# Inverse norms by ln and exp on ScalarE with one Newton step on GpSimd, an fp32 output projection, and a new instruction order

**Profiler page.** One profiled execution on the slowest core, in us unless ns is written; L12 is line 12 of the kernel. 1 busy time (PEld: TensorE's weight loads), 2 busy tenths in 40 slices (PEclk: granted clock), 3 DMA queues, 4 the chain that ended last, 5 costly groups with the idle time before them and its releaser, 6 DMA issues. The chain is left out here.

```text
span 414.4 us, 10901 instructions; the slowest of 8 cores (411.0 to 414.4 us)
## 1 busy us (share of the span) xinstructions
PE 359.4 (87%) x3883; PEld 292.6 (71%) x3883; DVE 352.7 (85%) x900; ACT 318.1 (77%) x971; POOL 262.1 (63%) x269
## 2 busy tenths in 40 slices
PE   3666899978989989999999889999989899969965
PEld 1345787767767767888976678977778677857854
DVE  2698879997978998978899998999999968995553
ACT  1463569879899679979777688978899898779831
POOL 1577698868666669754224865857878756857300
PEclk9986579999999999999999999999999999999997
DMA  7900013030010031020001020012101201102000
GB/s 153 320 20 0 2 31 78 11 79 19 8 42 1 2 78 28 2 52 3 2 1 40 0 54 2 2 27 54 27 2 40 52 3 26 27 2 67 2 13 25
DMA packets 9046, 14.45 MB, mean 35 GB/s; under 512 B 1312, under 2 KB 4000, under 8 KB 8992
## 3 DMA queue, kind: packets, MB, share of 16 engines
q1 hardware_dynamic: 8992, 13.75, 13.5%
HBM read 5.36 MB, written 0.52 MB: 14 GB/s over the span
## 5 line engine op out<-in xcount | busy, mean ns | idle before, releaser
L2893 POOL TENSOR_TENSOR T<-T,SIN 128x512 f32<-128x512 f32 x64 | 82.0, 1290 | 33.6 <-DVE SIN L1304 26.3
L2314 ACT ACTIVATE P<-PS,MX 128x128 f32<-128x128 f32 x256 | 93.0, 413 | 6.2 <-DVE MX L1341 5.4
L2910 POOL TENSOR_TENSOR P<-P,RI 128x512 f32<-128x512 f32 x64 | 66.6, 1047 | 25.5 <-DVE RI L1347 25.4
L2900 POOL TENSOR_TENSOR T<-T,RN 128x512 f32<-128x512 f32 x64 | 65.8, 1046 | 20.5 <-DVE RN L1335 19.8
L2314 ACT ACTIVATION_READ_ACCUMULATOR P<-PS,MX 128x1 f32 x256 | 63.5, 251 | 0.0
L1341 DVE TENSOR_REDUCE MX<-PS 128x4 f32<-128x512 f32 x64 | 43.2, 681 | 8.5 <-PE PS L506 8.2
L462 PE MATMUL PS<-WH,YH 128*128 128x512 f32 x96 | 45.4, 473 | 5.5 <-POOL WL L2872 1.8
L1286 DVE TENSOR_REDUCE SS<-SQ 128x8 f32<-128x512 f32 x64 | 42.2, 674 | 6.2 <-ACT SQ L2282 6.1
L2282 ACT ACTIVATE SQ<-PS 128x512 f32<-128x512 f32 x64 | 39.7, 641 | 7.2 <-PE PS L464 6.5
L1294 DVE TENSOR_TENSOR T<-PS,TAB 128x512 f32<-128x512 f32 x64 | 43.1, 679 | 1.6 <-ACT SQ L2282 0.8
L2321 ACT COPY PT<-PS 128x512 f32<-128x512 f32 x64 | 39.6, 649 | 6.0 <-PE PS L516 5.8
(11 more groups left out here) (143 smaller groups left out, 925.3 us busy)
## 6 DMA issues: line engine op xcount, KB each, us to landing
VP<-VP SPq DMA_DIRECT2D x60, 128.0 KB, 2.4
ROWS<-in_table_dram SPq DMA_DIRECT2D x2, 512.0 KB, 8.1
ROWS<-in_L_ffn_wqkv_dram SPq DMA_DIRECT2D x3, 256.0 KB, 7.3
ROWS<-in_L_ffn_wqkv_dram SPq DMA_DIRECT2D x1, 768.0 KB, 10.5
ROWS<-in_w_dram SPq DMA_DIRECT2D x1, 682.0 KB, 9.5
X<-in_L_attn_x_dram SPq DMA_DIRECT2D x4, 128.0 KB, 3.9
ROWS<-in_wo_dram SPq DMA_DIRECT2D x1, 512.0 KB, 7.7
out_dram<-X SPq DMA_DIRECT2D x4, 128.0 KB, 1.9
```

What stands on the lines that cost most here:

```text
L2314: ins = act.activation(P[:, g, p, :], PS[:, b, 128 * p:128 * p + 128], ACT.Exp, bias=MX[:, g, p:p + 1], accum_out=SM[:, g, p:p + 1])
L2893: pool.tensor_tensor(T1[:, k, :], T1[:, k, :], SIN[:, x, :], ALU.add).then_inc(added[x], 1)
L2900: pool.tensor_tensor(heads, heads, RN[:, t % 2, i, HEADS * x:HEADS * x + HEADS].unsqueeze(2).broadcast_to([128, HEADS, DH]), ALU.mult).the ...
L2910: pool.tensor_tensor(P[:, g], P[:, g], RI[:, g, :].unsqueeze(2).broadcast_to([128, NPAIR, 128]), ALU.mult).then_inc(p_scaled, 1)
```

**Old kernel.**

| what | value |
|---|---|
| median of 3 runs | 416.11 us (415.76 to 416.48) |
| the profiled execution: its own time | 416.17 us |
| its span on the slowest core | 414.4 us (the 8 cores: 411.0 to 414.4) |
| VectorE: the ten instructions of `root`, 16 turns | 58.6 us busy (lines 1319 to 1335) |
| ScalarE: 20 table loads | 25.7 us, 1283 ns each |
| ScalarE: copies of `o` as high parts (line 2326) | 19.8 us |
| GpSimd: smallest product, 128x2 (line 2919) | 195 ns |
| TensorE busy between 40 and 400 us of the span | 328.6 of 360 us |
| TensorE busy in the first 40 us, and in the last 14 us | 23.6 us, 7.3 us |
| granted TensorE clock, slowest core, mean | 0.960 |

**Computes.**

```python
def _layer(x, wqkv, qs, ksc, wo, lg, lb, w1, b1, w2, b2):       # 8 heads of 64, window 64
    h = shift_token(x)
    q, k, v = split(h @ wqkv)                                   # 128 -> 3 x 512
    q = q / clip(norm(q, axis=-1), 1e-12) * qs                  # per row and head
    k = k / clip(norm(k, axis=-1), 1e-12) * ksc
    q, k = rotary_xpos(q, k)
    o = local_attention(q, k, v)
    x = x + o @ wo                                              # 512 -> 128
    h = layernorm(shift_token(x)) * lg + lb
    a, g = split(h @ w1 + b1)                                   # 128 -> 2 x 341
    return x + (a * gelu(g)) @ w2 + b2

x = x + 0.5 * ffn(layernorm(x))          # ffn is two such layers
x = x + attention(layernorm(x))          # causal, over all 1024 rows
x = x + 0.5 * ffn(layernorm(x))
```

**Change tried.**

- `root` is gone. VectorE only clamps the sums of squares (one instruction a turn); ScalarE takes the logarithm and then exp(-0.5 x) of it; GpSimd refines the result in one Newton step of four small instructions.
- ScalarE's tables are loaded by hand, 24 loads in the program: 12 of a set that holds both exp and ln, and 12 of the set with gelu.
- `o` and `wo` stay whole in fp32: ScalarE's copy remains, VectorE's subtraction of the high part and the splitting of `wo` at the start are gone, and the projection is 4 fp32 matmuls a turn in place of 12 in fp32r.
- The order of instructions on every engine, of the DMA loads and of the users of the PSUM banks is another one.

```diff
-ROOT = 10
-CUBIC = 1.25, 0.375, 1.875
+NEWTON = 4
...
-            sp.dma_start(raw_wo, a["wo"]).then_inc(wo_in, 16)
+            sp.dma_start(WO[:].rearrange("p l n m -> p (l n m)"), a["wo"]).then_inc(wo_in, 16)
...
         def wo(t):
...
             for p in range(NPAIR):
-                pe.matmul(to, WOH[:, l, p, :], OTH[:, p, :], start=(p == 0), stop=False)
-                pe.matmul(to, WOL[:, l, p, :], OTH[:, p, :], start=False, stop=False)
-                ins = pe.matmul(to, WOH[:, l, p, :], OTL[:, p, :], start=False, stop=(p == NPAIR - 1))
+                ins = pe.matmul(to, WO[:, l, p, :], OT[:, p, :], start=(p == 0), stop=(p == NPAIR - 1))
...
         def sum_squares(t, i, x):
-            on.wait_ge(normed, ROOT * (t - 2) + 1)
+            on.wait_ge(normed, NEWTON * (t - 1))
...
-        def root(t, k):
...
+        def clamp_norms(t):
+            ss = SS[:, t % 2].rearrange("p i h -> p (i h)")
+            for x in (Q, K):
+                on.wait_ge(summed[x], TPC * (t + 1))
+            dve.tensor_scalar(ss, ss, 1e-24, None, ALU.max).then_inc(clamped, 1)
...
-        def rest_of_o(t, i):
-            on.wait_ge(o_hi, TPC * t + i + 1)
-            dve.tensor_tensor(OTL[:, :, 128 * i:128 * i + 128],
-                              PS[:, BANK[f"O{i}", t], :].rearrange("p (n k) -> p n k", n=NPAIR),
-                              OTH[:, :, 128 * i:128 * i + 128].bitcast(F32), ALU.subtract).then_inc(o_copied, 1)
...
+        def exp_and_ln_tables():
+            act.preload_act_table_set("natural_log_exp_and_others")
+
+        def gelu_tables():
+            act.preload_act_table_set("gelu_and_others")
...
+        def log_norms(t):
+            on.wait_ge(clamped, t + 1)
+            on.wait_ge(guessed, t)
+            act.activation(LOGS[:], SS[:, t % 2].rearrange("p i h -> p (i h)"), ACT.Ln).then_inc(logged, 1)
+
+        def guess_roots(t):
+            for x in (Q, K):
+                on.wait_ge(scaled[x], TPC * (t - 1))
+            on.wait_ge(logged, t + 1)
+            act.activation(RN[:, t % 2].rearrange("p i h -> p (i h)"), LOGS[:], ACT.Exp, scale=-0.5).then_inc(guessed, 1)
...
-        def split_o(t, i):
+        def copy_o(t, i):
...
-            act.copy(OTH[:, :, 128 * i:128 * i + 128],
-                     PS[:, BANK[f"O{i}", t], :].rearrange("p (n k) -> p n k", n=NPAIR)).then_inc(o_hi, 1)
+            act.copy(OT[:, :, 128 * i:128 * i + 128],
+                     PS[:, BANK[f"O{i}", t], :].rearrange("p (n k) -> p n k", n=NPAIR)).then_inc(o_copied, 1)
...
+        def newton(t, k):
+            z, done = t % 2, NEWTON * t + k
+            ss, y = [buf[:, z].rearrange("p i h -> p (i h)") for buf in (SS, RN)]
+            on.wait_ge(normed, done)
+            if k == 0:
+                on.wait_ge(guessed, t + 1)
+                ins = pool.tensor_tensor(ROOTS[:], ss, y, ALU.mult)
+            elif k == 1:
+                ins = pool.tensor_tensor(ROOTS[:], ROOTS[:], y, ALU.mult)
+            elif k == 2:
+                ins = pool.tensor_scalar(ROOTS[:], ROOTS[:], -0.5, 1.5, ALU.mult, ALU.add)
+            else:
+                ins = pool.tensor_tensor(y, y, ROOTS[:], ALU.mult)
+            ins.then_inc(normed, 1)
```

More of the change, by code:

```diff
@@ L233, in build_program @@
     at, stages = 0, []
-    for width in (DEPTH * 3 * INNER, DEPTH * 2 * HID, DEPTH * INNER, 4 * NTILE * DH, C_END - C_CAU, 256, 256):
+    for width in (DEPTH * 3 * INNER, DEPTH * 2 * HID, 4 * NTILE * DH, C_END - C_CAU, 256, 256):
         stages.append(staged[:, at:at + width])
@@ L441, in _ @@
         move_v(14, 1)
+        move_v(15, 0)
+        move_v(15, 1)
         store(12)
-        move_v(15, 1)
-        move_v(15, 0)
         store(13)
@@ L754, in _ @@
         turn_p(1, 2)
+        turn_p(1, 3)
         values(1, 0)
-        turn_p(1, 3)
-        project(3, 0, K)
+        project(3, 1, Q)
+        values(1, 1)
         turn(2, 0, Q)
-        values(1, 1)
         project(3, 1, K)
-        project(3, 1, Q)
+        turn(2, 1, Q)
+        turn_back(0)
         turn(2, 0, K)
+        wo(1)
         project(3, 0, V)
-        turn_back(0)
-        turn(2, 1, Q)
-        wo(1)
         to_gate(0, 0)
+        turn(2, 1, K)
         scores(2, 0)
-        turn(2, 1, K)
         to_gate(0, 1)
@@ L838, in _ @@
         values(4, 0)
+        project(5, 1, V)
         values(4, 1)
-        turn_back(3)
         project(6, 0, K)
         project(6, 0, Q)
-        turn(5, 0, K)
-        project(6, 1, Q)
+        turn_back(3)
         turn(5, 0, Q)
         project(6, 1, K)
-        project(5, 1, V)
-        project(6, 0, V)
+        project(6, 1, Q)
+        turn(5, 0, K)
+        to_gate(3, 0)
         turn(5, 1, K)
-        turn(5, 1, Q)
+        to_gate(3, 1)
         scores(5, 0)
-        to_gate(3, 0)
-        to_gate(3, 1)
         to_gate(3, 2)
@@ L856, in _ @@
         to_up(3, 1)
+        turn(5, 1, Q)
+        to_up(3, 2)
+        down(3)
         scores(5, 1)
         wo(4)
+        turn(6, 0, Q)
         turn(6, 0, K)
-        to_up(3, 2)
-        turn(6, 0, Q)
-        down(3)
-        project(6, 1, V)
+        project(6, 0, V)
+        turn_p(5, 0)
         scores(6, 0)
-        turn_p(5, 0)
-        turn_p(5, 1)
+        turn(6, 1, K)
         turn_rows(4)
         project(7, 0, K)
+        turn_p(5, 1)
+        project(7, 0, Q)
+        project(6, 1, V)
         turn(6, 1, Q)
-        project(7, 0, Q)
-        turn(6, 1, K)
+        project(7, 1, K)
         turn_p(5, 2)
+        scores(6, 1)
+        values(5, 0)
         turn_p(5, 3)
-        scores(6, 1)
-        project(7, 1, K)
-        values(5, 0)
+        turn_p(6, 0)
         turn_back(4)
-        turn_p(6, 0)
+        project(7, 1, Q)
+        project(7, 0, V)
         values(5, 1)
-        project(7, 1, Q)
         turn_p(6, 1)
-        project(7, 0, V)
-        wo(5)
         to_gate(4, 0)
@@ L886, in _ @@
         turn_p(6, 2)
+        wo(5)
+        to_gate(4, 2)
         values(6, 0)
-        to_gate(4, 2)
+        turn_p(6, 3)
         to_up(4, 0)
         to_up(4, 1)
+        to_up(4, 2)
         turn_rows(5)
-        to_up(4, 2)
         down(4)
         turn(7, 0, K)
-        turn_p(6, 3)
+        project(7, 1, V)
         turn(7, 0, Q)
-        project(7, 1, V)
         turn_y(4)
+        turn(7, 1, Q)
         values(6, 1)
-        turn(7, 1, Q)
         turn_back(5)
@@ L952, in _ @@
         project(8, 0, K)
+        project(8, 0, Q)
+        project(8, 0, V)
         to_gate(7, 0)
+        to_gate(7, 1)
         a_turn(2)
-        project(8, 0, Q)
+        project(8, 1, V)
+        to_up(7, 0)
+        to_gate(7, 2)
+        turn_ln(9)
+        to_up(7, 1)
+        a_project(2, Q)
         project(8, 1, K)
-        project(8, 0, V)
-        a_project(2, Q)
         project(8, 1, Q)
-        to_gate(7, 1)
-        to_gate(7, 2)
-        to_up(7, 0)
-        to_up(7, 1)
-        turn_ln(9)
+        a_project(2, V)
@@ L982, in _ @@
-        turn(8, 1, Q)
-        scores(8, 0)
-        project(9, 1, V)
-        a_turn_p(5, 1)
-        scores(8, 1)
-        a_turn_p(5, 0)
+        project(9, 1, Q)
+        turn(8, 1, K)
+        scores(8, 0)
+        a_turn_p(4, 1)
+        turn(8, 1, Q)
+        scores(8, 1)
+        project(9, 1, V)
+        a_turn_p(5, 0)
+        a_turn_p(5, 1)
+        project(9, 1, K)
+        a_turn(3)
         a_values(4)
-        a_turn(3)
+        turn_p(8, 0)
         a_values(5)
-        turn_p(8, 0)
+        a_project(3, Q)
@@ L1024, in _ @@
         turn_p(9, 3)
+        turn_back(8)
         values(9, 0)
         values(9, 1)
+        project(10, 0, V)
+        to_gate(8, 0)
         turn_ln(11)
-        to_gate(8, 0)
+        wo(9)
+        to_up(8, 0)
         to_gate(8, 1)
-        project(10, 0, V)
-        wo(9)
-        project(11, 0, Q)
-        to_up(8, 0)
-        turn_rows(9)
-        to_gate(8, 2)
-        to_up(8, 1)
-        project(11, 0, K)
-        to_up(8, 2)
-        project(10, 1, V)
-        project(11, 1, Q)
+        to_gate(8, 2)
+        turn(10, 0, K)
+        turn_rows(9)
+        to_up(8, 1)
+        to_up(8, 2)
+        project(11, 0, K)
+        project(11, 0, Q)
         turn(10, 0, Q)
         down(8)
-        turn(10, 0, K)
+        project(10, 1, V)
+        project(11, 0, V)
+        turn_back(9)
         project(11, 1, K)
-        turn(10, 1, Q)
-        turn_back(9)
-        project(11, 0, V)
         turn(10, 1, K)
-        scores(10, 0)
+        project(11, 1, Q)
         to_gate(9, 0)
@@ L1052, in _ @@
         to_gate(9, 2)
+        turn(10, 1, Q)
         to_up(9, 0)
+        scores(10, 0)
         to_up(9, 1)
+        project(12, 0, K)
         to_up(9, 2)
-        project(12, 0, K)
         scores(10, 1)
+        down(9)
+        turn(11, 0, K)
         project(12, 0, Q)
-        down(9)
+        turn(11, 0, Q)
         project(11, 1, V)
-        turn(11, 0, Q)
+        turn(11, 1, K)
+        turn_p(10, 0)
+        scores(11, 0)
+        turn_p(10, 1)
+        turn(11, 1, Q)
```

(573 more changed lines are left out.)

1345 lines of the change are left out of this document (592 added, 753 removed), and 111 rows, old and new, of the table USERS.

**Outcome.** Run time went down by 4.8%.

| | before | after |
|---|---|---|
| median | 416.3 us (415.76 to 416.7, 4 runs) | 396.12 us (395.92 to 396.19, 4 runs) |
| span of the slowest core | 414.4 us | 394.3 us (the 8 cores: 391.1 to 394.3) |
| mean granted TensorE clock of that core | 0.960 | 0.961 |

The ratio after to before is 0.9515, with a 95% interval of 0.9499 to 0.9532: 20.2 us less.

The account below looks back on a forecast made before the run. TensorE and VectorE were taken to bound the kernel, each also waiting for the other. From 416.1 us, 9 us of TensorE's projection and 10 us of its idle time came off: 397 us, taken as 398, range 386 to 411.

Parts of the forecast that it names:

- Step 1: VectorE: dropping the low parts of o (21.6 us) and root instructions (58.6 us) frees about 69 us, to 284; no longer a bound.
- the 11.5 us allowed: VectorE: the one clamp a turn that comes back costs at most 716 ns each, 11.5 us.
- Step 2: TensorE's projection: a turn goes from 1.4 to 0.9 us; 16 turns give about 9 us, nearly all on the path.
- Step 3: TensorE's 31 us idle between 40 and 400 us shrink by 10 us, VectorE answering sooner; the span's ends stay.
- Step 4: ScalarE's small instructions (8 us) and table loads (5 us) give about 331 us; GpSimd's (16 us) give 276; neither bounds.
- The sum: Whole kernel: 416.1 - 9 - 10 = 397 us, taken as 398 us.
- The strongest counter-case: Inverse norms cross two in-order queues; ScalarE's 13 us falls on the path, VectorE relief in slack: about 420 us; slower 0.10.

**Why the prediction was right in its time and wrong in two steps.**

**The main cause.** The kernel fell from 416.3 to 396.1 us by the new algorithms (inverse norms by ln, exp and a Newton step; the projection in fp32) together with the new order of instructions; neither does it alone. With both algorithms in the old order and VectorE freed as much as in the kernel after (293.5 us busy), the time was 412.8 us, 3.7 us less than before. With the new order and the old algorithms it was 465.3 us, 49 us more. So the last 16.7 us (412.8 - 396.1) come only with both. In both mixed kernels the moved instructions stand where they were put by hand; whether another order would serve the old algorithms better was not tried.

**What the new order needs.** Two things, and which is the larger isn't shown. The first is free VectorE time: nine small VectorE instructions a turn for which no other engine waits, put into the kernel after, cost 35.5 us (431.6 us) with the chain to the inverse norms still at 3.5 us, though VectorE is idle for a quarter of the span of the kernel after. The second is the short chain: the real root instructions in the same places cost 53.8 us (450.0 us) with only 24.9 us more of VectorE's busy time, against 51.2 us for the nine instructions that nobody waits for; the chain grew from 3.3 to 6.9 us a turn, and GpSimd waited 64.9 us for the inverse norms. A part of either cost stands in TensorE's own time for the same matmuls, 371.2 and 380.3 us busy against 354.3 in the kernel after, at mean granted clocks of 0.935 and 0.913 against 0.961. The split projection put back cost 14.8 us (411.0 us).

**Step 1, VectorE is relieved by about 69 us to 284: the direction right, the size a little large.** It fell by 59.9 us to 292.8. The clamp came at 8.0 us, within the 11.5 us allowed. The gap is in how the rows add up: neighbouring VectorE instructions overlap in the records (in the kernel before one starts at 108.67 us and lasts 0.66 us, the next starts at 109.25), so summed durations exceed the busy time. The durations alone fell from 404.8 to 333.4 us, by 71.4.

**Step 2, TensorE gains 9 us by four fp32 matmuls in place of twelve fp32r ones: wrong.** The term was no gain but a loss of 2 to 3.5 us: from the first matmul to the next group a turn took 1.57 us before and 1.71 us after (means of 16; medians 1.51 and 1.73). The step read six records of the second product of the feed-forward part, in fp32, as six matmuls. They are three, since the profile records each fp32 matmul twice: after the change the four matmuls of a turn show as eight. The six records of 1.46 us in all, the last 0.39 us long, stand 0.21 us apart ((1.46 - 0.39) / 5), so a matmul of two records takes about 0.43 us, and a turn by this pace 4 x 0.43 = 1.7 us against 12 x 0.12 = 1.4 us: no gain. With the projection alone in fp32, TensorE was busy for 6.3 us more than before (at a mean granted clock of 0.940 against 0.960), and the time still fell by 3.2 us, through the relief of the other engines. The Trainium skill ("FP8 and Floating Point Precision", TensorE Precision Notes) says that true fp32 takes four passes through the array; the trace comes near it, with 0.43 us for an fp32 matmul of 256 columns against 0.12 us in fp32r, 3.6 times as much.

**Step 3, TensorE's idle time shrinks by 10 us because VectorE answers sooner, and the ends of the span stay: right in kind, but it left the new order out.** On the slowest core the idle time shrank by 15.0 us, from 55.0 to 40.0. The ends did stay: TensorE is idle for 16.4 of the first 40 us before and for 15.1 after. With the order kept, both new algorithms took the idle time to 47.1 us (410.9 - 363.8), 7.9 less. But TensorE was busy for 4.4 us longer there, so the time fell by 3.7 us only, and the idle time that longer busy times fill is no gain. Waits also moved: TensorE's weight loads waited 13.5 us for the normalised heads, against 4.6 us before. The new order, which the prediction put at nothing, brought the rest: against the old order with the same algorithms, TensorE ran the same matmuls in 9.5 us less busy time and was idle for 7.1 us less. About half of the 9.5 us is clock: of TensorE's busy time 28.9 us fell in stretches at half the full granted clock in the old order and 19.2 us in the new one, and 9.7 us less at half speed are worth about 4.9 us, an estimate. The rest of the 9.5 us stays open.

**Step 4, ScalarE and GpSimd take up the work and don't become the bound: right.** The small ScalarE instructions took 236 and 229 ns (0.25 us forecast), those on GpSimd 217 to 253 ns (0.2 to 0.3 forecast). ScalarE ended at 326.3 us (331 forecast), GpSimd at 273.0 (276 forecast, though its own terms, 262.1 and 16, add up to 278). The switch between table sets cost what the trace of before had shown: a load of 1283 ns, in the kernel before with the gelu behind it starting right at its end (the load at 131.43 us, the gelu at 132.72). The Trainium skill ("ScalarE: Activation LUTs", What ACT_TABLE_LOAD costs) gives the same 1283 ns and adds a drain to 2.66 us in all; the drain isn't seen in this case's trace, where 1.29 us pass from the load's start to the gelu's.

**The sum.** 397 us were worked out and 396.1 measured, and the nearness is luck: a TensorE term of 9 us that wasn't there was made up by the missing term for the new order. With the order kept, as the prediction's terms had it, the time was 412.8 us.

**The strongest counter-case**, ScalarE's new work and the hand-over through two queues on the path (420 us), did not come: GpSimd waited only 6.3 us in all for ScalarE's exp, and the chain through three engines took 3.3 us against 7.1 us on VectorE alone, where ten instructions stood between others.

**What stays open.** In the old order the ln, the exp and the Newton step stood where the trace of before suggested, so 3.7 us is what these places give and no limit. Which engine's order carries the 16.7 us was not tried, and the 4.9 us for the clock are an estimate. The new load order alone made the old kernel slower by 4 us (420.4 us), so it isn't a gain that stands by itself.

**What to carry to other kernels.**

In this kernel, whose engines work off fixed, interleaved orders, freeing an engine gave little until the orders were made anew, and the same work put back by hand into the new order cost far more than it had given: 3.7 us one way and 69 us the other. Elsewhere, too, judge an engine's slack by adding a dummy load to it (instructions whose results nobody reads), not by its idle share; here 26% of idle time hid a cost of 35.5 us. Before pricing a matmul from a group's count, compare the count with the source: an fp32 matmul can stand in the records twice.
